# A graph attention layer on one core: the last three chunks divided and stored in other places

**Profiler page.** The page is one execution under the profiler, slowest core; times in us unless marked ns, Lnnn a source line. Parts: engine busy times, 40 slices in busy tenths (PEclk is TensorE's granted clock), DMA queues, the critical chain, the costliest instruction groups (busy, mean ns, idle before and its releaser), DMA issues.

```text
span 1047.1 us, 21530 instructions
## 1 busy us (share of the span) xinstructions
PE 896.9 (86%) x5548; PEld 747.5 (71%) x5548; DVE 790.5 (75%) x2141; ACT 333.8 (32%) x768; POOL 754.8 (72%) x814
## 2 busy tenths in 40 slices
PE   6669888888899889898889888979988989889896
PEld 6658777777677677677677777767767767767784
DVE  8767886776777777678677777777777867867675
ACT  6233332233233233233233323323323323332240
POOL 5477777777777777777777777777777777777760
PEclk9879999999999999999999999999999999999898
DMA  9696454454445445445445444444544544544420
GB/s 247 181 345 175 117 166 120 116 147 137 114 125 161 114 121 165 114 119 157 124 116 160 124 114 139 147 114 122 163 114 118 164 117 116 154 130 117 122 62 16
DMA packets 116171, 143.80 MB, mean 137 GB/s; under 512 B 39856, under 2 KB 97072, under 8 KB 109872
## 3 DMA queue, kind: packets, MB, share of 16 engines
q1 hardware_dynamic: 90688, 88.99, 26.7%
q0 software_dynamic: 25024, 54.50, 22.4%
q10 hardware_dynamic: 432, 0.00, 0.0%
HBM read 126.95 MB, written 16.46 MB: 137 GB/s over the span
## 4 chain that ended last, share of the span: by engine, by line
POOL 69%; issue 24%; ACT 2%; DMA 1%; DVE 1%; PE 1%; POOLq 1%; SPq 0%
POOL rows L435 69%; ACT hot_memory L677 1%; PE agg_ps L577 1%; DMA table<-hot_memory 1%; DMA xn<-x 0%; ACT he L666 0%; DMA rows<-table,idx 0%; ACT spread L652 0%; POOLq L235 0%; PE turn_ps L481 0%; PE proj_ps L493 0%; DVE bn L771 0%; POOLq L71 0%; POOL normal L419 0%; POOLq L227 0%
## 5 line engine op out<-in xcount | busy, mean ns | idle before, releaser
L435 POOL DMA_INDIRECT rows<-table,idx x782 | 738.7, 945 | 250.1 <-issue 238.0
L577 PE MATMUL agg_ps<-msg,hot_memory 128*128 128x264 f32 x1568 | 414.5, 404 | 0.3 <-DVE msg L988 0.3
L577 PEld LDWEIGHTS agg_ps<-msg,hot_memory 128*128 128x128 f32 x1568 | 292.3, 199 | 42.9 <-DVE msg L988 0.8
L531 PE MATMUL proj_ps<-w_edge_t,xe 128*128 128x132 f32 x1568 | 274.8, 312 | 0.0
L531 PEld LDWEIGHTS proj_ps<-w_edge_t,xe 128*128 128x128 f32 x1568 | 242.9, 193 | 13.0 <-ACT turned L691 0.2
L691 ACT ACTIVATE turned<-turn_ps 128x512 bf16<-128x512 f32 x196 | 117.0, 597 | 397.6 <-PE turn_ps L519 387.5
L698 ACT ACTIVATE he<-proj_ps 128x432 f32<-128x432 f32 (+1 forms) x294 | 139.0, 490 | 107.2 <-PE proj_ps L532 107.2
L532 PE MATMUL proj_ps<-window,turned 128*128 128x12 bf16 x784 | 134.5, 172 | 0.0
L519 PE MATMUL turn_ps<-ident,hot_memory 128*128 128x128 f32 x784 | 128.4, 288 | 2.2 <-DVE hot_memory L844 2.2
L919 DVE TENSOR_REDUCE scan_ps<-he 128x64 f32<-128x192 f32 x49 | 18.6, 380 | 147.5 <-DMA rows<-table,idx 138.4
L844 DVE TENSOR_TENSOR hot_memory<-wt_ps,rel 128x1024 f32<-128x1024 f32 x98 | 119.3, 1220 | 0.0
(11 more groups left out here) (110 smaller groups left out, 804.4 us busy)
## 6 DMA issues: line engine op xcount, KB each, us to landing
xe<-edge SPq DMA_DIRECT2D x49, 1024.0 KB, 5.0
rows<-table,idx POOLq DMA_INDIRECT x782
runs<-dst_runs SPq DMA_DIRECT2D x49, 192.0 KB
base_rows<-base SPq DMA_DIRECT2D x98, 64.0 KB
out<-result SPq DMA_DIRECT2D x98, 64.0 KB
table<-hot_memory SPq DMA_DIRECT2D x12, 272.0 KB, 3.9
xn<-x SPq DMA_DIRECT2D x6, 512.0 KB, 7.1
base<-xn SPq DMA_DIRECT2D x3, 1024.0 KB
```

The source lines that it names most:

```text
L435: g_.indirect_dma_start(out=rows[:, q, t, :], out_offset=None, in_=table[:, :], in_offset=bass.IndirectOffsetOnAxis(ap=idx[:, q, t:t + 1], ...
L531: pe.matmul(proj_ps[n % 2][:, o:o + ROW], xe[:, q, t, :], w_edge_t[:, :], start=True, stop=True)
L577: pe.matmul(agg_ps[s][:, 0:G * GC], hot[:, q, t, :], msg[:, t, :, :].rearrange("p g k -> p (g k)"), start=(t == s * HALF), stop=False)
```

**Timings so far.**

| what | value |
|---|---|
| time, median of 3 | 1049.64 us (1049.2 to 1051.14) |
| the profiled execution: its own time, its span | 1048.91 us, 1047.1 us |
| PE busy | 896.9 us (86%) |
| DVE busy | 790.5 us (75%) |
| POOL busy | 754.8 us (72%) |
| ACT busy | 333.8 us (32%) |
| row fetches on POOL (L435) | 782 of 945 ns, with 250.1 us of idle time before them |
| share of POOL in the chain that ended last | 69%, and 24% issue |

**Reference program.**

```python
h = jnp.maximum(_layernorm(x, axis=-1), 0.0)
h_src = (h @ W_src.T).reshape(n, H, D)
h_dst = (h @ W_dst.T).reshape(n, H, D)
e_src = jnp.einsum('nhd,hd->nh', h_src, attn_src)
e_dst = jnp.einsum('nhd,hd->nh', h_dst, attn_dst)
a = _edge_softmax(_leaky_relu(e_src[src] + e_dst[dst]), dst, n)
h_neigh = jax.ops.segment_sum(a[:, :, None] * h_src[src], dst, num_segments=n)
h_edge = (X_edge @ W_edge.T).reshape(-1, H, D)
e_edge = jnp.einsum('ehd,hd->eh', h_edge, attn_edge)
a2 = _edge_softmax(_leaky_relu(e_edge + e_dst[dst]), dst, n)
h_edge_agg = jax.ops.segment_sum(a2[:, :, None] * h_edge, dst, num_segments=n)
return x + (h_dst + h_neigh + h_edge_agg).reshape(n, H * D)
```

**Patch.** Chunk 46 is divided and finished at the head of chunk 48's softmax, before its wait for rows. Chunks 47 and 48 are divided by a new function `part`, one half at a time, into rows of a free input buffer, and each half is stored by itself. Chunk 47's halves are divided ahead of the first and of the second message of chunk 48. In chunk 48 the two padding tiles are left out of the transposes, projections, messages and sums.

```diff
+        end_buffer = xe[:, (chunks - 3) % BUFS, :, :]
+        part_rows, part_own, part_other = (end_buffer[:, 4 * k:4 * k + 4, :] for k in range(3))
+        part_divisors = below
...
+        def real(c, some):
+
+            return [t for t in some if t < gathers(c)]
+
+        def packs_of(c):
+            return [real(c, p) for p in packs if real(c, p)]
+
+        def last_one(c):
+            return isinstance(c, int) and c == chunks - 1
...
             over(sp, chunks, BUFS, step)
-            store_windows(chunks - 2)
-            store_windows(chunks - 1)
+            for k in range(4):
+                u = 2 * (chunks - 2) + k
+                sp.wait_ge(S["part_ready"], k + 1)
+                first = sp.value_load(hm_i[0:1, 0, u:u + 1], min_val=0, max_val=nodes)
+                sp.wait_ge(S["windows_out"], u * 16)
+                sp.dma_start(out[bass.ds(first, P), :], part_rows[:, k, :]).then_inc(S["windows_out"], 16)
...
-                for t in range(s * HALF + t0, s * HALF + t1):
+                for t in real(d, range(s * HALF + t0, s * HALF + t1)):
                     pe.matmul(agg_ps[s][:, 0:G * GC], hot[:, q, t, :], msg[:, t, :, :].rearrange("p g k -> p (g k)"),
                               start=(t == s * HALF), stop=False)
...
                 act.wait_ge(S["agg_done"], u + 1)
-                wait(act, S["result_ready"], d)
+                if last_one(d):
+                    act.wait_ge(S["part_ready"], s + 1)
+                else:
+                    wait(act, S["result_ready"], d)
...
+                if last_one(c):
+                    window_out(c - 1, 0)
+                    exps(c)
+                    window_out(c - 1, 1)
+                    return
                 exps(c)
...
+            def part(d, s):
+
+                k = 2 * (d - chunks + 2) + s
+                q = d % BUFS
+
+                def link(ins, step):
+
+                    ins.then_inc(S["part_link"], 1)
+                    v.wait_ge(S["part_link"], 4 * k + step)
+
+                v.wait_ge(S["agg_out"], 2 * d + s + 1)
+                window_sums = agg_sb[:, s, :].rearrange("p (g k) -> p g k", k=GC)
+                share = part_divisors[:, s, :]
+                link(v.tensor_scalar(share, window_sums[:, :, DH], 0.5, None, ALU.max), 1)
+                link(v.reciprocal(share, share), 2)
+                for g0, out_rows in ((0, part_own[:, k, :]), (HEADS, part_other[:, k, :])):
+                    last = v.tensor_tensor(out_rows.rearrange("p (g k) -> p g k", k=DH), window_sums[:, g0:g0 + HEADS, 0:DH],
+                                           bc(share[:, g0:g0 + HEADS], 2, DH), ALU.mult)
+                link(last, 3)
+                v.wait_ge(base_in[q], 32 * (d // BUFS + 1))
+                link(v.tensor_tensor(part_own[:, k, :], base_rows[:, q, s, :], part_own[:, k, :], ALU.add), 4)
+                v.tensor_tensor(part_rows[:, k, :], part_other[:, k, :], part_own[:, k, :], ALU.add
+                                ).then_inc(S["part_ready"], 1)
+
...
-                windows_before = not (isinstance(d, int) and d < 2)
+                windows_before = not (isinstance(d, int) and d < 2) and not last_one(d)
+                if last_one(d):
+                    v.wait_ge(S["msg_ready"], 2 * d)
+                    divide(d - 2)
+                    finish(d - 2, i + (q - 2) // BUFS, (q - 2) % BUFS)
...
                 for s in range(2):
+                    if last_one(d):
+                        part(d - 1, s)
                     if s == 1 and ahead(d, i, q, 2):
                         one_hot(*ahead(d, i, q, 2), 0)
...
-                    a, b = s * HALF, (s + 1) * HALF
+                    a, b = s * HALF, min((s + 1) * HALF, gathers(d))
...
             over(v, chunks, BUFS, step)
-            v.wait_ge(S["msg_ready"], 2 * chunks)
-            for d in (chunks - 2, chunks - 1):
-                divide(d)
-                finish(d, d // BUFS, d % BUFS)
+            for s in range(2):
+                part(chunks - 1, s)
```

More of the change, by code:

```diff
@@ L211, in gnn_program @@
             weights_ready rescale_ready diag_ready factors_ready wt_ready msg_ready
-            agg_done agg_out carried final_link half_result result_ready windows_out
+            agg_done agg_out carried final_link half_result result_ready windows_out part_link part_ready
             any_fill any_in any_ids any_fetched any_turned any_z any_zt any_spread any_logits any_below any_exps
@@ L517, in turn @@
                 pe.wait_ge(S["hot_ready"], 2 * c + m // (quads // 2) + 1)
-                for j in range(4):
+                for j in range(len(real(c, range(4 * m, 4 * m + 4)))):
                     last = pe.transpose(turn_ps[m % 2][:, j * P:(j + 1) * P], hot[:, q, 4 * m + j, :], ident[:, :])
@@ L528, in project @@
                     pe.wait_ge(S["parts_ready"], c + 1)
-                for j, t in enumerate(packs[n]):
+                for j, t in enumerate(real(c, packs[n])):
                     o = j * HROW
@@ L536, in front_rest @@
             def front_rest(c, i, q):
-                for n in range(len(packs)):
+                for n in range(len(packs_of(c))):
                     project(c, i, q, n)
@@ L690, in turned_copy @@
                 wait(act, S["proj_ready"], c * len(packs))
-                act.activation(turned[:, 4 * m:4 * m + 4, :], turn_ps[m % 2][:, :].rearrange("p (a f) -> p a f", a=4),
+                n = len(real(c, range(4 * m, 4 * m + 4)))
+                act.activation(turned[:, 4 * m:4 * m + n, :], turn_ps[m % 2][:, 0:n * P].rearrange("p (a f) -> p a f", a=n),
                                ACT.Copy).then_inc(S["turned_out"], 1)
@@ L697, in he_copy @@
                 act.wait_ge(S["proj_ready"], c * len(packs) + n + 1)
-                act.activation(he[:, q, packs[n][0]:packs[n][-1] + 1, :],
-                               proj_ps[n % 2][:, 0:len(packs[n]) * HROW].rearrange("p (a f) -> p a f", f=HROW), ACT.Copy
+                some = real(c, packs[n])
+                act.activation(he[:, q, some[0]:some[-1] + 1, :],
+                               proj_ps[n % 2][:, 0:len(some) * HROW].rearrange("p (a f) -> p a f", f=HROW), ACT.Copy
                                ).then_inc(S["he_ready"], 1)
             def front_rest(c, i, q):
-                for n in range(len(packs)):
+                for n in range(len(packs_of(c))):
                     he_copy(c, i, q, n)
@@ L917, in softmax @@
                 v.wait_ge(gather_sem[q], 16 * (TILES * i + gathers(d)))
-                v.wait_ge(S["he_ready"], (d + 1) * len(packs))
+                v.wait_ge(S["he_ready"], d * len(packs) + len(packs_of(d)))
                 link(v.tensor_reduce(edst_edge, he[:, q, :, ROW:HROW].rearrange("p t (a h) -> p t h a", a=PARTS),
@@ L986, in softmax @@
                                     rows[:, q, a:b, 0:P].rearrange("p t (h k) -> p t h k", k=DH),
-                                    w[:, :, 0:HEADS, :].to_broadcast([P, HALF, HEADS, DH]), ALU.mult)
+                                    w[:, :, 0:HEADS, :].to_broadcast([P, b - a, HEADS, DH]), ALU.mult)
                     v.tensor_tensor(msg[:, a:b, HEADS:G, 0:DH],
                                     he[:, q, a:b, 0:P].rearrange("p t (h k) -> p t h k", k=DH),
-                                    w[:, :, HEADS:G, :].to_broadcast([P, HALF, HEADS, DH]), ALU.mult
+                                    w[:, :, HEADS:G, :].to_broadcast([P, b - a, HEADS, DH]), ALU.mult
                                     ).then_inc(S["msg_ready"], 1)
```

**Outcome.** Change in run time: -0.37%.

The changed kernel takes 1045.77 us (median of 6, 1045.2 to 1046.26); the kernel before, timed with it, 1049.38 us (median of 6). The ratio is 0.9963, with a 95% interval of 0.9951 to 0.9974. The profiled execution took 1046.26 us with a span of 1044.4 us.

A forecast was written before the change was run, and what follows sets the result against it. GpSimd's row fetches set the pace, but the change acts on the chain after the last rows arrive. Terms -0.4 + 0.7 + 0.2 - 0.9 - 0.6 - 2.4 = -3.4 us gave 1046.2 us, range 1044.7 to 1048.0.

The forecast's parts named there:

- chunk 46 divided in the wait for rows: VectorE, before chunk 48's softmax: the 2.19 us division fits in the 3.76 us wait for rows, saving about 0.4 us.
- chunk 47's first half ahead of the messages: VectorE, before chunk 48's messages: a half division of 1.6 us, with 0.73 us idle there, costs about +0.7 us.
- its second half between the messages: VectorE, between chunk 48's two messages: chunk 47's second half division ends about when TensorE needs the carry, costing +0.2 us.
- two padding tiles less: TensorE, chunk 48's last sums: two tiles fewer of the last eight, which took 3.56 us, saves 0.9 us.
- last division over half a chunk: VectorE, end of the run: the last division covers only half of chunk 48, saving 0.6 us.
- last store no longer behind another: Final store: half of chunk 48 is out already, so the store follows its result by about 0.8 us: -2.4 us.
- The strongest rival: Tail: both half divisions of chunk 47 cost 3.2 us in full and the last store still waits, giving about 1050.5 us.
- Two stores went one after the other: End of the kernel before: the reason given for the final store's issue 3.3 us after the last result; term -2.4 us.

**Why the prediction came out right.**

The forecast was 1046.2 us, 3.4 us less than before, in a range of 1044.7 to 1048.0; the changed kernel took 1045.77 us, 0.9963 of before (0.9951 to 0.9974). **The main cause is that the last chunk is divided and stored by halves.** The store of its first half is issued before the second half's division is done, so that no store is still landing when the last result is there, and the last division is half as wide. That part alone, put into the kernel before, gave 1046.49 us against 1049.32 (ratio 0.9972, 0.9960 to 0.9983). The stretch from the start of the last chunk's softmax to the end shrank from 27.8 to 24.8 us by it, where the whole change brings it to 24.4 us. How the remaining 0.8 us of the time is made up is not resolved by the times, as the two intervals overlap.

The terms of the sum, with what the profiles before and after show, and what undoing a part did to that stretch (us):

| term of the prediction | forecast | profiles before and after | with the part undone |
|---|---|---|---|
| chunk 46 divided in the wait for rows | -0.4 | -0.23 | put back in the softmax: +0.2 |
| chunk 47's first half ahead of the messages | +0.7 | +0.66 | chunk 47 not divided at all: -0.8 |
| its second half between the messages | +0.2 | +0.19 | (in the line above) |
| two padding tiles less | -0.9 | -0.89 | put back: +1.6 |
| last division over half a chunk | -0.6 | -0.60 | not undone alone |
| last store no longer behind another | -2.4 | -2.53 | both stores held until the end: +1.65 |
| sum | -3.4 | -3.4 | |

Why did it hold? The two largest savings were waits that the trace before had on its last path, and most moves were priced where they were to land. Two half divisions of 1.6 us each, put ahead of the messages, did not cost 3.2 us: the first began in a gap of VectorE and the second ended about when TensorE wanted the carry. Without them the stretch was 0.8 us shorter. The strongest rival, 1050.5 us (1050.9 by the forecast's own terms), needed both of them in full and a last store that waits for the one before it; in the changed kernel the last store was issued 3.11 us after that one and 0.74 us after its result.

Four steps were off, and that their sum came out is in part luck:

- Dividing chunk 46 ahead of the softmax was put at 0.4 us, since TensorE seemed to wait only 0.36 us for VectorE ahead of the matmul of the softmax's scan. The row that this was read from was misread. It shows idle time of TensorE's weight load, not of its matmuls, and with the division gone the weight load was idle for 0.34 us at the same place, with nothing to wait for. That the size came near is luck. The matmul began 4.55 us after the softmax, against 4.57 before: TensorE, busy with chunk 47's sums, set that time in both. The 0.23 us that were won came behind the matmul, where VectorE took up its result 0.44 us after its start instead of 0.65, having no division to end first. With the division put back the stretch was 0.2 us longer, and the time was the same (1045.71 us). The wait for rows was not the point of it either. In the profile after, the softmax started when ScalarE had copied the projections, 0.52 us after VectorE was free.
- Chunk 47's first half was put at +0.7 us, though 1.6 us less the gap of 0.73 us is 0.9. It measured +0.66, as the operations of the division overlap with their neighbours at both ends.
- "Two padding tiles less: -0.9 us" was the sums on TensorE only. Put back into the changed kernel, the padding lengthened the stretch by 1.6 us in one run. The sums account for 0.89 us of it. The messages are then wider too, and with a division in front of them they hold up the carry: it followed the first message copy after 6.83 us instead of 6.29. So the term is worth more because of another part of the same change. The last 0.2 us came after the last store.
- "Two stores went one after the other" was right about the wait but took its size from one pair of stores. With both last stores held until the end in the changed kernel they were 1.70 us apart, and the time rose by 2.05 us. In the old kernel the last pair was 2.42 and 2.74 us apart in two profiles, although the pair ahead of it was 1.73 us apart in both. Of the 2.53 us saved, 1.7 us are one store behind another, 0.1 us a quicker issue after the result (0.84 to 0.74 us), and some 0.7 us belong to that longer pair. Most of these 0.7 us is a load of instructions: an 8 KB packet of the instruction queue ran for 0.51 and 0.68 us in the two profiles while the pair's first store was going out, and eight of the store's 128 rows began only as it ended, 0.43 and 0.71 us late. The remaining 0.3 us stays open. In the changed kernel all but a few of the last store's rows were out by then. The forecast's -2.4 us held since it was read from a pair so delayed, and since the change happened to leave that delay behind.

The row of a store is 0.33 us long and says nothing of all this. The Trainium skill, in "Perfetto Trace Analysis", section "DMA Instruction — HWDGE (DVE, Sync)", says that the profiled window of such an instruction leaves out the movement of the data, and that the semaphore is updated only once the write is completed. By that rule a store behind another costs a landing, and the trace agrees: 1.69 to 2.74 us from one issue to the next where one waited for the other, for rows of 0.33 us.

**What to carry to other kernels.**

Where outputs must be stored in order, the end of a run is a chain of landings: let every piece but the last land under work that is still going on, and make the last piece's own arithmetic as short as it can be. Price a move off a chain by the second path: ask what would still hold up the engine that the chain feeds, and do not take an idle row ahead of a weight load for it, as that was 0.36 us with the division and 0.34 us without it. Compare tails from a common event, here the start of the last softmax, since that start moved by 1.9 us between two profiles of the same kernel (1019.30 and 1021.17 us, both of the kernel before).

**What the runs showed of the hardware.**

The start of the last softmax hung on TensorE's clock as well as on rows. The windows of the changed kernel (stretch and its length, busy us of each engine with instructions, granted clock, DMA share, GB/s) show a fall to half, which is 1.2 of 2.4 GHz, within the kernel's last 50 us:

```profile
core 0: us, PE busy (x) PEld busy (x) DVE busy (x) ACT busy (x) POOL busy (x), PEclk, DMA share, GB/s
1000.00:1005.00 5.00, 2.60 (x11) 1.72 (x11) 3.73 (x15) 0.00 (x0) 3.78 (x4) 0.81 0.24 56
1005.00:1010.00 5.00, 5.00 (x17) 3.95 (x16) 3.18 (x12) 1.17 (x2) 3.77 (x4) 0.51 0.29 69
1010.00:1015.00 5.00, 5.00 (x28) 4.15 (x27) 3.57 (x9) 1.20 (x5) 3.77 (x4) 1.00 0.37 95
```

TensorE was busy for 2.60 of 5 us in the stretch in which the clock fell, and busy throughout before it came back. The same stretches in the first profile of the kernel before:

```profile
1000.00:1005.00 5.00, 4.50 (x26) 3.40 (x25) 3.35 (x15) 0.71 (x2) 3.78 (x5) 1.00 0.27 61
1005.00:1010.00 5.00, 4.57 (x26) 3.55 (x25) 4.33 (x16) 1.98 (x5) 3.78 (x5) 1.00 0.30 69
```

There it was busy for 4.50 us in the stretch from 1000 to 1005 and the clock stayed at 1.00 until 1020. Chunk 47's last messages were done at 1015.1 us there and at 1017.0 us in the changed kernel, although its last row fetch had been issued 1.1 us earlier. This fits the changed kernel's later start of the last softmax (1020.02 against 1019.30). The Trainium skill, in "TensorE: Matmul & The Clock Gate", section "What's actually happening", has it that the throttled state is the default and that activity releases it; these rows agree.

Eight profiles were taken in all, and they fall in two groups. In two of them, the first of the kernel before and the one with chunk 47 not divided, the clock stayed at 1.00 from 1000 to 1020, and the last softmax waited for its rows. In the other six the clock fell between 1000 and 1010 (to between 0.51 and 0.85 in the second half of that stretch), and the last softmax waited for ScalarE to copy TensorE's projections. The second profile of the unchanged kernel before is one of the six (0.66), so the fall is not the work of the change. No run set the clock apart from the rest.
